# An attention and expert layer on eight cores: tokens loaded ahead of the folding weights, queries turned in two groups, output weights folded inside the attention loop

**Profile.** The page is one execution under the profiler, slowest core; times in us unless marked ns, Lnnn a source line. Parts: engine busy times, 40 slices in busy tenths (PEclk is TensorE's granted clock), DMA queues, the critical chain, the costliest instruction groups (busy, mean ns, idle before and its releaser), DMA issues.

```text
span 115.9 us, 2405 instructions; the slowest of 8 cores (113.8 to 115.9 us)
## 1 busy us (share of the span) xinstructions
PE 105.4 (91%) x874; PEld 85.2 (73%) x874; DVE 73.8 (64%) x212; ACT 63.8 (55%) x156; POOL 61.0 (53%) x54
## 2 busy tenths in 40 slices
PE   6776598999999999799999999999999699999990
PEld 6644287747248885776898999898978588888990
DVE  0137436565984889969878987785754578433471
ACT  4601315225538676777998779695698302225540
POOL 0001013038784049993657038658699697895420
PEclk9999999999999999999999999999999958999999
DMA  1699999999999999970000000000000000000001
GB/s 45 149 261 308 287 318 353 254 342 431 306 304 335 342 341 354 319 264 25 0 0 6 0 0 0 6 0 3 0 6 0 3 0 0 0 0 6 3 0 45
DMA packets 4092, 15.69 MB, mean 135 GB/s; under 512 B 560, under 2 KB 1584, under 8 KB 3824
## 3 DMA queue, kind: packets, MB, share of 16 engines
q1 hardware_dynamic: 3936, 15.47, 41.4%
q10 hardware_dynamic: 144, 0.07, 0.2%
HBM read 15.40 MB, written 0.13 MB: 134 GB/s over the span
## 4 chain that ended last, share of the span: by engine, by line
PE 65%; DMA 9%; DVE 8%; POOL 6%; ACT 4%; SPq 3%; issue 3%; DVEq 0%; ACTq 0%; POOLq 0%
PE ps L1243 11%; DMA wqn<-in_wqn 9%; POOL lo L865 6%; PE ps L1067 6%; PE ps L1265 5%; PE ps L1145 4%; PE ps L982 4%; PE ps L931 4%; PE ps L975 3%; PE ps L981 3%; PE ps L1107 3%; PE ps L1087 3%; PE ps L1139 3%; PE ps L1117 2%; PE ps L1026 2%
## 5 line engine op out<-in xcount | busy, mean ns | idle before, releaser
L865 POOL TENSOR_TENSOR lo_first<-w_first,w_hi 128x1536 fp32r<-128x1536 f32 x4 | 13.8, 3456 | 10.2 <-ACT w_hi L407 10.2
L787 POOL TENSOR_TENSOR rstd<-var_e,half_neg 128x4 f32<-128x4 f32 (+1 forms) x3 | 2.6, 867 | 19.5 <-DVE var_e L523 19.5
L387 ACT ACTIVATE probs<-ps,neg_use 128x128 f32<-128x128 f32 x32 | 9.0, 358 | 1.4 <-DVE neg_use L640 1.4
L761 DVE TENSOR_TENSOR act_lo<-ps,act_hi 128x256 fp32r<-128x256 f32 x8 | 3.4, 425 | 7.1 <-ACT act_hi L473 6.8
L473 ACT ACTIVATE act_hi<-ps 128x256 fp32r<-128x256 f32 x8 | 3.1, 384 | 8.6 <-PE ps L1252 8.6
L1139 PEld LDWEIGHTS ps<-v_either,probs_t 128*128 128x128 f32 x48 | 6.4, 189 | 1.3 <-issue 0.8
L1145 PE MATMUL ps<-k_tok,probs_t 128*64 128x65 f32 x192 | 7.4, 226 | 0.0
L397 ACT ACTIVATE probs_t<-ps 128x512 f32<-128x512 f32 x8 | 4.8, 605 | 4.1 <-PE ps L1107 4.1
L1145 PEld LDWEIGHTS ps<-k_tok,probs_t 128*64 128x64 f32 x192 | 6.2, 137 | 1.0
L1139 PE MATMUL ps<-v_either,probs_t 128*128 128x130 f32 x48 | 6.8, 277 | 0.1
L1067 PE MATMUL ps<-k_t,q_e 128*128 128x128 f32 x48 | 6.7, 275 | 0.0
(11 more groups left out here) (220 smaller groups left out, 305.6 us busy)
## 6 DMA issues: line engine op xcount, KB each, us to landing
w_first<-in_w_exp SPq DMA_DIRECT2D x4, 768.0 KB, 25.9
wo<-in_wo SPq DMA_DIRECT2D x1, 2048.0 KB, 24.2
wqn<-in_wqn SPq DMA_DIRECT2D x2, 768.0 KB, 11.5
wqn<-in_w_exp SPq DMA_DIRECT2D x2, 768.0 KB, 23.3
x_tok<-in_xk SPq DMA_DIRECT2D x2, 512.0 KB, 12.7
wmod_b<-in_wmod_b SPq DMA_DIRECT2D x1, 1024.0 KB, 17.4
x_t<-in_w_exp SPq DMA_DIRECT2D x1, 768.0 KB, 18.8
x_tok<-in_w_exp SPq DMA_DIRECT2D x1, 768.0 KB, 20.7
```

The lines of the kernel that those rows point to most:

```text
L387: act.activation(probs[:, p % 2, u * P:(u + 1) * P], sx(p % 2)[:, u * P:(u + 1) * P], ACT.Exp, bias=bias[:, u:u + 1]).then_inc(exp_x, 1)
L865: pool.tensor_tensor(w_parts[e][1][:, :, parts], w_exp[e][:, :, parts], w_parts[e][0][:, :, parts].bitcast(F32), ALU.subtract).then_inc(lo ...
```

**Old kernel.**

| | before |
|---|---|
| time, median of 3 runs (us) | 117.28 (116.66 to 119.11) |
| profiled execution, its own time (us) | 117.65 |
| its span, slowest core (us) | 115.9 (the eight cores 113.8 to 115.9) |
| mean granted TensorE clock | 0.985 on cores 0 and 7, 0.998 to 1.0 on the others |
| busy, TensorE / VectorE / ScalarE / GpSimd (us) | 105.4 / 73.8 / 63.8 / 61.0 |
| chain that ended last | PE 65%, DMA 9%, DVE 8%, POOL 6% |
| DMA | 15.69 MB, near its full rate until about 52 us |

**Task.**

```python
def attention(h, wq_a, q_ln, wq_b, wkv_a, kv_ln, wkv_b, wo):     # S = 1024 tokens, HID = 256, 16 heads
    q = rmsnorm(h @ wq_a.T, q_ln) @ wq_b.T                        # 192 -> 16 x (128 latent part + 64 rotary part)
    q_nope, q_pe = split(q)
    ckv = h @ wkv_a.T                                             # 64 latent + 64 rotary columns
    kv = rmsnorm(ckv[..., :64], kv_ln);  k_pe = ckv[..., 64:]
    q_pe, k_pe = rope(q_pe), rope(k_pe)
    w = wkv_b.reshape(16, 256, 64);  q_absorb, out_absorb = w[:, :128], w[:, 128:]
    q_abs = einsum("bhsd,hdc->bhsc", q_nope, q_absorb)
    scores = (q_abs . kv + q_pe . k_pe) * 192 ** -0.5             # causal
    x = softmax(scores) @ kv
    x = einsum("bhsc,hdc->bhsd", x, out_absorb)
    return x.transpose(0, 2, 1, 3).reshape(b, s, 2048) @ wo.T

sa, ca, ga, sb, cb, gb = (silu(c) @ wmod) in six parts;  ga, gb = sign(g) * max(|g|, 0.25)
x = x + ga * attention(layernorm(x) * (1 + ca) + sa)
x = x + gb * experts(layernorm(x) * (1 + cb) + sb)                # 8 experts of 256 x 256, top 2, computed densely
```

**Patch.** The two loads of key tokens, the rotary weights and the rotary factors are issued ahead of `kab` and `wqn`. TensorE works in that order: tokens and key projections, rotary query products, then the two foldings. The second, 64-row halves of the query products are laid out so that two of them stand on different rows of the array; the matmuls of a folding alternate between its two column halves. Only the first eight heads are turned before the first scores; the other eight follow `scores_first(0)`, with the gate product. `fold_v2` moves wholly into passes 1 to 4 of the loop, and the output products of pairs 0 to 2 into pass 5. ScalarE, VectorE and GpSimd follow this order. No product or copy of data is left out of the computation.

```diff
@@ -263,15 +266,17 @@
             sp.dma_start(x_tok[:, QCOL:], xk_d[:, QCOL:]).then_inc(ld["xk_q"], 16)
+            for g in range(2):
+                cols = slice(g * HALF, (g + 1) * HALF)
+                sp.dma_start(x_tok[:, cols], xk_d[:, cols]).then_inc(ld[f"xk{g}"], 16)
+            sp.dma_start(wqp1[:], wqp1_d).then_inc(ld["wqp"], 16)
+            for g in range(2):
+                sp.dma_start(wqp2[QL2 * g:QL2 * (g + 1), :], wqp2_d[:, g * BANK:(g + 1) * BANK]).then_inc(ld["wqp"], 16)
+            sp.dma_start(rope_s[:], rope_d).then_inc(ld["rope"], 16)
             sp.dma_start(kab[:], kab_d).then_inc(ld["kab"], 16)
                 sp.dma_start(wqn[:, cols], wqn_d[:, cols]).then_inc(ld[f"wqn{g}"], 16)
-                cols = slice(g * HALF, (g + 1) * HALF)
-                sp.dma_start(x_tok[:, cols], xk_d[:, cols]).then_inc(ld[f"xk{g}"], 16)
-            sp.dma_start(rope_s[:], rope_d).then_inc(ld["rope"], 16)
-            sp.dma_start(wqp1[:], wqp1_d).then_inc(ld["wqp"], 16)
-            sp.dma_start(wqp2[:], wqp2_d).then_inc(ld["wqp"], 16)
             sp.dma_start(mask_s[:], mask_d).then_inc(ld["mask"], 16)
...
@@ -302,9 +309,10 @@
 
-            def take_a1(g):
+            def take_a(g):
                 act.wait_ge(a_mm, g + 1)
-                act.activation(a_1[:, g * BANK:(g + 1) * BANK], ps[:, A1_BANK + g, :], ACT.Copy).then_inc(a1_done, 1)
+                act.activation(a_1[:, g * BANK:(g + 1) * BANK], ps[:, A1_BANKS[g], :], ACT.Copy).then_inc(a1_done, 1)
+                act.activation(a_2[:, g * HID:(g + 1) * HID], ps[:, A2_BANKS[g], 0:HID], ACT.Copy).then_inc(a2_done, 1)
 
...
@@ -315,38 +323,38 @@
 
+            take_turned(0)
             act.wait_ge(cq_done, 1)
             act.activation(sq_q, cq[:], ACT.Square, accum_out=ssq[:, SQ:SQ + 1]).then_inc(sq_done, 1)
-            take_a1(0)
-
+
+            take_turned(1)
             act.wait_ge(qs_done, 2)
             act.activation(cq_t1[:], ps[:, CQT_BANK, 0:P], ACT.Copy, scale=q_s[:, 0:1]).then_inc(cqt_done, 1)
-            act.activation(cq_t2[:], ps[0:QL2, CQT_BANK, P:2 * P], ACT.Copy, scale=q_s[0:QL2, 1:2]).then_inc(cqt_done, 1)
+            act.activation(cq_t2[:], ps[:, CQT_BANK, P:2 * P], ACT.Copy, scale=q_s[:, 1:2]).then_inc(cqt_done, 1)
 
 
-            take_turned(0)
-            take_turned(1)
-            take_a1(1)
             take_turned(2)
             key_squares(1)
+            take_a(0)
 
             def absorbed(g):
-                act.wait_ge(qp_mm, 3 * g + 1)
+                act.wait_ge(qa_mm, g + 1)
                 act.wait_ge(sq_done, NT + 1)
-                act.activation(half(q_tok, g)[:, :, ROPE:DH],
-                               ps[:, A2_BANK + g, :].rearrange("p (h c) -> p h c", c=KVL), ACT.Copy).then_inc(qabs_done, 1)
+                act.activation(q_pairs[:, 4 * g:4 * g + 4, :, ROPE:DH].rearrange("p n o c -> p o n c"),
+                               ps[:, QA_BANKS[g]:QA_BANKS[g] + 2, 0:HID].rearrange("p o (n c) -> p o n c", c=KVL),
+                               ACT.Copy).then_inc(qabs_done, 1)
 
                 act.activation(q_t[:, :, 4 * j:4 * j + 4, :].rearrange("p b h q -> p h b q"),
-                               ps[:, QT_BANKS[j % 2], :].rearrange("p (h b q) -> p h b q", h=4, b=2),
+                               ps[:, QT_BANKS[j], :].rearrange("p (h b q) -> p h b q", h=4, b=2),
                                ACT.Copy).then_inc(qt_act, 1)
...
@@ -362,19 +370,17 @@
                 act.wait_ge(v2_mm, b + 1)
-                act.activation(v2[:, 2 * b:2 * b + 2].rearrange("p a d -> p (a d)"), ps[:, V2_BANKS[b], :], ACT.Copy,
+                act.activation(v2[:, 2 * b:2 * b + 2].rearrange("p a d -> p (a d)"), ps[:, V2_BANK, :], ACT.Copy,
                                scale=v_col).then_inc(v2_done, 1)
 
-            absorbed(0)
+            take_keys()
+            take_a(1)
             act.wait_ge(ld["mask"], 16)
             act.activation(mask_b[:], mask_s[:], ACT.Copy).then_inc(round_done, 1)
-            take_keys()
+            absorbed(0)
             absorbed(1)
-            act.wait_ge(ga_mm, 1)
-            act.activation(ga[:], ps[:, GA_BANK, 0:HID], ACT.Copy).then_inc(ga_done, 1)
             take_queries(0)
             own_part(0)
-            take_queries(2)
 
...
@@ -411,31 +418,38 @@
             def take_scores(g):
-                act.wait_ge(lmax_done, g + 1)
+                act.wait_ge(sl_mm, g + 1)
+                if g == 0:
+                    act.wait_ge(lmax_done, 1)
                 act.activation(s_last[g], ps[:, T_BANKS[g], :].rearrange("p (n k) -> p n k", n=4), ACT.Copy).then_inc(sl_done, 1)
 
-            own_part(1)
             take_scores(0)
+            take_queries(2)
+            take_queries(3)
             act.wait_ge(kt_act, 1)
             act.activation(k_hi[:], k_t[:, 0:BANK], ACT.Copy).then_inc(khi_done, 1)
-            for j in range(1, 4):
-                upper_queries(j)
+            upper_queries(1)
+            act.wait_ge(ga_mm, 1)
+            act.activation(ga[:], ps[:, GA_BANK, 0:HID], ACT.Copy).then_inc(ga_done, 1)
+            take_scores(1)
             act.wait_ge(sl_done, 1)
+            act.wait_ge(qpe_done, 3)
+            act.wait_ge(qpe_dve, 1)
             exps(0)
-            take_scores(1)
-            take_v2(0)
-            take_v2(1)
+            own_part(1)
+            upper_queries(2)
+            upper_queries(3)
             uppers = ((), (0,), (), (1,), (2,), (3,), (), (5,))
                 take_first(p)
-                if p < 2:
-                    take_v2(2 + p)
                 if p >= 1:
                     take_att(p - 1)
+                if 1 <= p <= 4:
+                    take_v2(p - 1)
                 if p + 1 < NP:
...
@@ -867,12 +882,12 @@
             bounded(ga, ga_step)
-            for b in range(3):
+            for b in range(2):
                 gate_v2(b)
-            lower_queries(2)
-            gate_v2(3)
-            lower_queries(3)
-            for e in range(GATED):
+            lower(0)
+            for b in range(2, 4):
+                gate_v2(b)
+            for e in range(1, GATED):
                 lower(e)
...
@@ -925,11 +940,13 @@
                 for i in range(8):
-                    h, cols = 8 * g + i, slice(i * KVL, (i + 1) * KVL)
-                    for part in range(3):
-                        bank, at = (A1_BANK, KVL * part) if part < 2 else (A2_BANK, 0)
-                        mm = pe.matmul(ps[at:at + KVL, bank + g, cols], wqn_v[:, h, KVL * part:KVL * (part + 1)], kab[:, h, :],
-                                       start=True, stop=True)
+                    h = 8 * g + i
+                    for part in (0, 1, 2) if h % 2 == 0 else (1, 0, 2):
+                        at = KVL * (part if part < 2 else h % 2)
+                        first = i // 2 * KVL + (HID * (h % 2) if part < 2 else 0)
+                        cols = slice(first, first + KVL)
+                        mm = pe.matmul(ps[at:at + KVL, A1_BANKS[g] if part < 2 else A2_BANKS[g], cols],
+                                       wqn_v[:, h, KVL * part:KVL * (part + 1)], kab[:, h, :], start=True, stop=True)
                 mm.then_inc(a_mm, 1)
...
@@ -976,33 +991,40 @@
 
-            def query_products(w1, w2, bank, g):
-                cols = slice(g * BANK, (g + 1) * BANK)
-                pe.matmul(ps[:, bank + g, :], cq_t1[:], w1[:, cols], start=True, stop=False)
-                pe.matmul(ps[:, bank + g, :], cq_t2[:], w2[:, cols], start=False, stop=True).then_inc(qp_mm, 1)
-
-            pe.wait_ge(ld["kab"], 16)
-            fold_queries(0)
-            pe.wait_ge(cqn_done, 1)
-            pe.transpose(ps[:, CQT_BANK, 0:P], cqn[:, 0:P], ident)
-            pe.transpose(ps[0:QL2, CQT_BANK, P:2 * P], cqn[:, P:QL], ident).then_inc(cqt_mm, 1)
+            def rotary_queries():
+                for g in range(2):
+                    pe.matmul(ps[:, WQP_BANK + g, :], cq_t1[:], wqp1[:, g * BANK:(g + 1) * BANK], start=True, stop=False)
+                for g in range(2):
+                    rows = slice(QL2 * g, QL2 * (g + 1))
+                    pe.matmul(ps[:, WQP_BANK + g, :], cq_t2[rows, :], wqp2[rows, :], start=False, stop=True).then_inc(qp_mm, 1)
+
+            def absorbed_queries(g):
+                pe.wait_ge(a1_done, g + 1)
+                pe.wait_ge(a2_done, g + 1)
+                for odd in range(2):
+                    cols = slice(g * BANK + odd * HID, g * BANK + (odd + 1) * HID)
+                    pe.matmul(ps[:, QA_BANKS[g] + odd, 0:HID], cq_t1[:], a_1[:, cols], start=True, stop=False)
+                for odd in range(2):
+                    rows = slice(QL2 * odd, QL2 * (odd + 1))
+                    mm = pe.matmul(ps[:, QA_BANKS[g] + odd, 0:HID], cq_t2[rows, :], a_2[rows, g * HID:(g + 1) * HID],
+                                   start=False, stop=True)
+                mm.then_inc(qa_mm, 1)
+
             turn_tokens(0)
             key_projections(0)
```

(136 more changed lines are left out.)

10 lines of the change are left out of this document (removed).

**Outcome.** Slower: a run takes 9.8% more time than it did.

| | before | after |
|---|---|---|
| time, median of 10 runs each (us) | 117.34 (116.66 to 119.11) | 129.43 (128.12 to 131.85) |
| ratio to before, 95% interval | | 1.098 (1.093 to 1.102) |
| profiled execution: own time, span of the slowest core (us) | 117.65, 115.9 | 128.18, 126.4 |
| busy PE / DVE / ACT / POOL (us) | 105.4 / 73.8 / 63.8 / 61.0 | 107.3 / 79.3 / 65.0 / 61.2 |
| TensorE's share of the chain | 65% | 53% |

The change made the kernel 12.1 us slower by the medians; between the two profiled executions it is 10.5 us.

What follows compares the result with a forecast made beforehand. TensorE was taken to bound the kernel where the change acts, also inside the loop. A loop start 4.5 us earlier minus 2 us more inside it gave about 2.5 us less, 114.8 us, with a range of 112.8 to 117.8.

Steps and rivals of the forecast that it cites:

- Ahead of the loop, forecast 4.5 us earlier: Before the loop: first scores some 5 us earlier, about 0.5 us lost again, so the loop starts about 4.5 us earlier.
- Pairing rows and columns of the array: Ahead of the loop on TensorE: may take another 1.5 to 2 us from the products and foldings.
- 0.5 us for the loss: Before or just behind the first exponentials: moved work on ScalarE and TensorE and second-group copies cost about 0.5 us.
- In the loop, forecast 2 us more from the moved folding: Inside the loop on TensorE: four output-folding parts at 1.01 us each where two stood before, 2 us more.
- That GpSimd's remainders start later and its idle 5.68 us has room for them: GpSimd: remainders start later, behind the last gated part; its idle 5.68 us has room, their ends move with the loop.
- The sum: Whole kernel: 4.5 us gained ahead of the loop minus 2 us lost inside it, about 2.5 us faster.
- The expert stage, forecast unchanged: Behind the loop: the expert stage was taken as unchanged.
- The forecast's own way to a slower kernel, 118.8 us: Loop: ScalarE binds, GpSimd's remainders pile up ahead of the second layernorm; 1 us more in each of four passes, 118.8 us.

**Why the prediction was wrong.**

The main cause: GpSimd's remainders of the expert weights, each a tensor_tensor of 3.45 us that reads SBUF (the on-chip memory), came to lie on small VectorE operations with two inputs in SBUF, which take 0.17 us and then took 2.8 to 3.2. These small operations stand between the scores and the softmax, VectorE does its work in order, and TensorE waited 2.1 and 5.1 us for what was queued behind them. With the changed kernel's work unaltered and only the order and the moments of GpSimd's operations changed, the time fell from 129.4 to 120.1 us. With three remainders replaced by fills, which write the same tile and read nothing, it was 118.3 us. In the kernel before, without any of the change, two remainders started later gave 130.7 us instead of the 118.4 measured beside it.

Point by point:

- **Ahead of the loop, forecast 4.5 us earlier: right as a sum, with two of its terms off.** On the slowest cores the first scores came at 34.7 us instead of 40.1, and the loop began at 41.4 instead of 47.0, 5.5 us earlier; by the median over the eight cores it began 4.7 us earlier. Pairing rows and columns of the array was put at 1.5 to 2 us. It gave 3.0: the two foldings of query weights fell from 4.07 to 3.10 us together, and the products with them and with the rotary weights from 8.03 to 5.97. About 1.4 us were lost again ahead of the first scores, 0.85 of it because TensorE waits longer there (1.57 us instead of 0.72). The forecast had put 0.5 us for the loss, and behind the first scores. That the two misses nearly cancel is luck.
- **In the loop, forecast 2 us more from the moved folding: the term was too small.** With the three remainders replaced by fills nothing blocked VectorE's small operations from pass 1 on. Passes 0 to 5 then took 36.6 us against 31.7 before, 4.9 us more. Passes 2 to 4 rose from 5.00 to 5.73 us and pass 5, with three more output products, to 6.30: 3.5 us. Passes 0 and 1 gave the rest. The forecast counted four foldings of 1.01 us less the two that the loop had, but the one taken out of pass 0 gave nothing back: TensorE then waited 1.34 us there for the queries of the second group, because ScalarE's part of them had moved behind the first exponentials, and on the slowest core its granted clock was 0.58 in the 3.9 us behind that wait. So the change without these conflicts brings nothing: 1.012 (1.005 to 1.018) of before, and not the 2.5 us less that were forecast.
- **That GpSimd's remainders start later and its idle 5.68 us has room for them: the step that failed.** Idle time was counted as an amount, and the blocking of VectorE by a remainder was put at nothing. It mattered where the remainders lay. In the kernel before, one remainder ended at 62.87 us and the two-input operation began at 62.91; another ended at 72.01, before one at 72.92. In the changed kernel the first remainder waits for the gate of the second part of the output weights only, so it did not start later but at 58.74 instead of 59.40, while the pass around it had moved. It ran over such an operation at 59.41. The second had to wait for the gates of the third and the fourth part, whose foldings now lie in passes 3 and 4. So the second and third ran back to back from 74.10 to 80.93, over two more.
- **The clock, not in the prediction, enlarged the loss.** Passes 3 and 5 took 9.62 and 14.47 us, against 5.73 and 6.30 without conflicts, 12.1 us too much. TensorE's waits in them are 2.10 and 5.07, together 7.2. The other 4.9 us are nearly all work at a lower clock behind these waits: the eight matmuls of a folding took 1.94 instead of 1.08 us, and eight output matmuls 3.62 instead of 1.89. The cores of one execution differ in this. On three of the eight the wait in pass 3 was as long, the granted clock stayed at 1.00 and the pass took 8.02 us instead of 9.62, so the clock cost 1.6 us there on the others. The first line below is the wait on core 4, the second the folding behind it:

```profile
63.07 0.41 PE L1116 MATMUL ps<-ident_s,q_all 128*64 128x128 f32 x2 [2.09 <-DVE q_all L678]
63.41 1.08 PE L1047 MATMUL ps<-wo,oab 128*64 128x256 f32 x8
```

The windows of the changed kernel, one pass without a wait and the two with one (window and its us; busy us of TensorE, its weight loads, VectorE, ScalarE and GpSimd; mean granted clock as a fraction of 2.4 GHz; DMA share and GB/s):

```profile
50.00:57.00 7.00, 7.00 (x72) 5.40 (x73) 5.09 (x15) 5.34 (x12) 1.28 (x1) 1.00 0.18 69
60.80:69.70 8.90, 6.80 (x57) 4.89 (x55) 6.59 (x18) 4.82 (x10) 2.66 (x2) 0.81 0.01 2
76.20:89.90 13.70, 8.63 (x57) 7.15 (x54) 8.34 (x15) 4.06 (x9) 8.17 (x3) 0.75 0.01 1
```

- **The sum.** On the slowest cores a start 5.5 us early, 4.8 us more in the loop without conflicts (passes 0 and 1 as the changed kernel has them) and 12.1 us with them give 11.4 us late at pass 6, where the trace has 78.60 before and 89.92 after, 11.3 us. The expert stage then gave 0.8 back, which makes the 10.5 us between the two profiled executions; the medians differ by 12.1. That the excess of passes 3 and 5 is also 12.1 is chance.
- **The expert stage, forecast unchanged: right.** From the turning of the normalised tokens to the end it took 24.6 us before and 23.8 after.
- **The forecast's own way to a slower kernel, 118.8 us, named the wrong mechanism.** It had ScalarE bind the loop and GpSimd's remainders pile up ahead of the second layernorm. ScalarE did not bind: with the fills, TensorE had no wait for it in passes 1 to 5. GpSimd's last remainder ahead of the second factor ended at 100.6 us instead of 89.8, about as late as the loop was. The case had the right engine and took it for a queue behind the loop, not for one that blocks VectorE inside it.

The Trainium skill has this rule, in "SBUF — State Buffer", section "Who interferes with whom": a VectorE instruction with two SBUF inputs contends with a GpSimd instruction that reads SBUF, not with one that only writes it, and a reduction never does. The traces agree: `neg_all` took 2.82 us beside a remainder and 0.17 beside a fill, and the reduction took 0.17 beside a remainder. The page also says that copies and tensor_scalar in a two-port mode can contend; the tensor_scalar of the normalisation, 3.5 us beside a remainder and 0.41 without, fits that, though no run here shows in which mode it ran.

What stays open: how much each moved piece of work costs by itself in passes 0 and 1 was read from traces and not run alone, and the version with all work and no blocked operation at all was not reached; the nearest took 120.1 us.

**What to carry to other kernels.**

Before anything is moved in a kernel where GpSimd and VectorE both work out of SBUF, list VectorE's two-input and tensor_scalar operations on the critical chain and the long GpSimd operations, with their times, and see by how much they miss one another: in the kernel before, one pair missed by 0.04 us, and once such pairs overlapped the kernel took 129.4 us, against 118.3 with fills in their place. Idle time of such an engine is no room until it is known what runs on the other one in it. Where an edit needs to be safe against shifts, tie each long GpSimd operation by a semaphore to the moment just behind the operations that it could block, one at a time, and look for the next such operation that it then meets.

**What the runs showed of the hardware.**

- A blocked VectorE operation shows as a long operation, not as a wait: `neg_all` counts 2.82 us of busy time and no idle time ahead of it. The chain names VectorE, and the cause shows in GpSimd's timeline. A duration far from the usual for the same line (0.17 against 2.82) is the sign.
- Between two remainders in a row VectorE gets one operation in. In the changed kernel the remainders ran from 74.10 to 80.93; `neg_all` ended at 77.58, in the break between them, the reduction ran, and `neg_sel` was then held until 80.96. So two in a row cost the chain two blocked operations.
- GpSimd is held up too: where the first three remainders of the changed kernel waited one each for a later set of the softmax bias, two remainders in a row took 7.58 us instead of 6.83, beside a cast of the same size on VectorE, which took 1.63 us instead of 0.95.
- An operation of 8 elements per partition can be held as well: scalar_tensor_tensor on 128x8 took 1.84 us beside a remainder against 0.23.
- After the same wait of TensorE the granted clock can fall on one core and stay on another: behind 2.1 us in pass 3 of the changed kernel it stayed at 1.00 on three cores of one execution and was 0.82 over the pass on the other five.
